# Routing weights of a mixture-of-experts kernel brought to the partitions by DMA instead of by one-hot matmuls

**Trace summary.** How to read it: one execution, slowest core, us unless ns; L and a number is a source line. 1 busy time by engine, 2 the same in 40 slices (tenths; PEclk the granted TensorE clock), 3 DMA queues, 4 the chain that set the end, 5 groups by cost and what they waited for, 6 DMA issues and landing times.

```text
span 835.4 us, 14188 instructions
## 1 busy us (share of the span) xinstructions
PE 782.3 (94%) x5088; PEld 574.1 (69%) x5088; DVE 534.7 (64%) x1172; ACT 313.2 (37%) x548; POOL 244.6 (29%) x149
## 2 busy tenths in 40 slices
PE   8888999899899989799999998999999999898998
PEld 4567888345578866588888886788887333347887
DVE  5787644777578555445655666775556688467754
ACT  1234443555443222333444433333331465513331
POOL 2614442400043444402222201343441300024441
PEclk9999999999999999999999999999999999999999
DMA  9801655000223104511111001222212000002220
GB/s 330 212 17 41 100 84 63 1 2 2 100 76 95 29 16 82 203 39 51 51 50 54 10 1 39 78 93 94 79 53 77 1 1 2 2 25 77 89 63 26
DMA packets 23140, 52.36 MB, mean 63 GB/s; under 512 B 3251, under 2 KB 7731, under 8 KB 23091
## 3 DMA queue, kind: packets, MB, share of 16 engines
q1 hardware_dynamic: 23091, 51.71, 22.2%
HBM read 49.01 MB, written 2.49 MB: 62 GB/s over the span
## 4 chain that ended last, share of the span: by engine, by line
PE 72%; DVE 12%; ACT 4%; issue 4%; POOL 4%; DMA 3%; SPq 2%; DVEq 0%; POOLq 0%; ACTq 0%
PE ps L1018 23%; PE ps L1029 12%; PE ps L2132 3%; PE ps L2095 3%; PE ps L2121 3%; PE ps L1412 2%; PE ps L161 2%; PE ps L1463 2%; PE ps L2048 2%; PE ps L2049 2%; PE ps L2050 2%; PE ps L1443 2%; PE ps L1002 1%; DMA l3x_q_stack<-l3x_m_turned 1%; DVE l2a_mix_top L2292 1%
## 5 line engine op out<-in xcount | busy, mean ns | idle before, releaser
L336 POOL TENSOR_TENSOR norm_rstd<-norm_var,minus_half 128x4 f32<-128x4 f32 (+1 forms) x10 | 11.2, 1118 | 230.0 <-DVE norm_var L385 209.9
L2175 POOL TENSOR_TENSOR l2a_w_rest<-l2a_w,l2a_w_top 128x1536 fp32r<-128x1536 f32 (+1 forms) x16 | 38.0, 2375 | 130.8 <-ACT l2a_w_top L2201 115.2
L1144 POOL TENSOR_TENSOR l2f_w_rest<-slots,l2f_w_top 128x768 fp32r<-128x768 f32 x25 | 47.9, 1918 | 64.9 <-ACT l2f_w_top L1076 54.5
L161 PE MATMUL ps<-zero_bf 128*128 128x512 bf16 x242 | 63.6, 396 | 2.9 <-POOL ones_row L190 2.9
L1564 DVE TENSOR_REDUCE l3x_top<-ps 128x1 f32<-128x512 f32 x64 | 43.1, 690 | 10.9 <-PE ps L1412 10.8
L1564 DVE TENSOR_REDUCE l1x_top<-ps 128x1 f32<-128x384 f32 x64 | 38.8, 622 | 16.1 <-PE ps L1416 15.8
L2286 DVE COPY l_kT<-ps 128x384 f32<-128x384 f32 x32 | 16.4, 552 | 42.7 <-PE ps L2107 42.7
L161 PEld LDWEIGHTS ps<-zero_bf 128*128 128x128 bf16 x242 | 23.3, 101 | 29.1 <-issue 5.2
L1144 POOL TENSOR_TENSOR l0f_w_rest<-slots,l0f_w_top 128x768 fp32r<-128x768 f32 x16 | 31.6, 1981 | 37.0 <-ACT l0f_w_top L1076 35.5
L1144 POOL TENSOR_TENSOR l3f_w_rest<-slots,l3f_w_top 128x768 fp32r<-128x768 f32 x16 | 30.6, 1920 | 38.8 <-ACT l3f_w_top L1076 32.9
L1018 PE MATMUL ps<-h_top,l2f_w_top 128*128 128x512 f32 x100 | 39.8, 398 | 0.3 <-POOL l2f_w_rest L1144 0.3
(11 more groups left out here) (466 smaller groups left out, 2380.0 us busy)
## 6 DMA issues: line engine op xcount, KB each, us to landing
slots<-in_moe_w SPq DMA_DIRECT2D x55, 384.0 KB, 3.1
l2a_w<-in_l2a_w SPq DMA_DIRECT2D x8, 768.0 KB, 4.5
k_stack<-in_fp_w SPq DMA_DIRECT2D x8, 384.0 KB, 12.4
k_stack<-l0x_k_bounce SPq DMA_DIRECT2D x12, 256.0 KB
l2a_w<-in_l2a_w SPq DMA_DIRECT2D x8, 256.0 KB, 3.0
z<-in_fp_s SPq DMA_DIRECT2D x4, 384.0 KB
k_stack<-in_fp_s SPq DMA_DIRECT2D x4, 384.0 KB
l0x_k_bounce<-l0x_k_parts SPq DMA_DIRECT2D x3, 512.0 KB, 5.0
```

Source lines behind the costliest of these rows:

```text
L161: nc.tensor.matmul(c.ps[:, bank, :], c.zero_bf[:, 0:P], c.zero_bf[:], start=True, stop=True, skip_group_check=True)
L1144: nc.gpsimd.tensor_tensor(w_rest[:, slot, :], slots[:, slot, :], w_top[:, slot, :], ALU.subtract)\
L2175: nc.gpsimd.tensor_tensor(w_rest[:, slot, lo:hi], w[:, slot, lo:hi], w_top[:, slot, lo:hi], ALU.subtract).then_inc(cut.sem, 2)
```

**Timings so far.**

| what | value |
|---|---|
| median of 3 runs | 839.55 us (837.21 to 839.81) |
| the profiled execution, its own time | 837.18 us |
| its span in the profile | 835.4 us |
| PE busy | 94% of the span |
| DVE, ACT, POOL busy | 64%, 37%, 29% |
| chain that ended last, by engine | PE 72%, DVE 12%, ACT 4%, issue 4%, POOL 4%, DMA 3% |
| of that chain, L1018 (gate, up) and L1029 (down) | 23% and 12% |
| SP's DMA queue | 51.71 MB, 22.2% of 16 engines' span |

**Reference program.**

```
logits = t @ gate_w.T
probs = softmax(logits)
topv, topi = top_k(probs, 6)
topv = topv / sum(topv)
cw = zeros((T, E)).at[arange(T)[:, None], topi].add(topv)
g = einsum('td,eid->eti', t, eg_w)
u = einsum('td,eid->eti', t, eu_w)
hh = silu(g) * u
routed = einsum('eti,edi,te->td', hh, ed_w, cw)
shared = silu(t @ sg_w.T) * (t @ su_w.T) @ sd_w.T
out = x + routed + shared
```

**Modification.** The weights stay float32. `weightT` becomes a float32 tile with E + 1 rows, and DVE's split into three parts (four steps) goes; the turn and the copy work on float32. The tiles 0 and 1 of a stage still get their weights from PE, now by float32 matmuls with a selector of two tiles' width that ACT widens from bf16 ahead of the norm's evacuations. For the tiles from 2 on, SP writes `weightT` to memory (`bounce`), waits for it, and reads for each tile the rows of its experts back, each row spread over the partitions that belong to the expert, into one of four slots of a new SBUF tile `routing`. There are two such DMAs for every tile, with 16 to 112 partitions each. SP's program is written out instead of looped, and its loads from tile 6 on stand behind the write to memory and alternate with the reads. DVE writes its first product over the up part in PSUM instead of in SBUF, and its second product reads that and the weights from SBUF. Since the up bank is now read until the second product, gate_up(j) waits for the second product of tile j-2.

```diff
-        self.R = 3 * (E + 1)
+        self.R = E + 1
...
-        self.parts = sb("parts", [P, TT, 3, E + 1], BF16)
...
     def turn(self, pe):
         pe.wait_ge(self.split.sem, self.split.at(1))
         for t in range(TT):
-            last = self.nc.tensor.transpose(self.turned_bf[0:self.R, t * P:(t + 1) * P],
-                                            self.parts[:, t].rearrange("p a e -> p (a e)"), self.c.ident_bf[:])
+            last = self.nc.tensor.transpose(self.turned_ps[0:self.R, t * P:(t + 1) * P], self.work["weight"][:, t, :],
+                                            self.c.ident[:])
         last.then_inc(self.turned.sem, 1)
...
-        self.nc.scalar.copy(self.c.weightT[0:self.R, :], self.turned_bf[0:self.R, 0:T]).then_inc(self.kept.sem, 1)
+        self.nc.scalar.copy(self.c.weightT[0:self.R, :], self.turned_ps[0:self.R, 0:T]).then_inc(self.kept.sem, 1)
...
-        settle(dve, own, V.scalar_tensor_tensor(out=weight[:, :, 0:E], in0=prob[:], scalar=self.gate,
-                                                in1=inv[:].unsqueeze(2).broadcast_to([P, TT, E]), op0=ALU.mult,
-                                                op1=ALU.mult))
+        weighted = V.scalar_tensor_tensor(out=weight[:, :, 0:E], in0=prob[:], scalar=self.gate,
+                                          in1=inv[:].unsqueeze(2).broadcast_to([P, TT, E]), op0=ALU.mult, op1=ALU.mult)
         if name == "l3":
+            settle(dve, own, weighted)
             es = c.rows[:, ROW["expert_scale"]:ROW["expert_scale"] + E]
-            settle(dve, own, V.tensor_tensor(weight[:, :, 0:E], weight[:, :, 0:E],
-                                             es.unsqueeze(1).broadcast_to([P, TT, E]), ALU.mult))
-        settle(dve, own, V.tensor_copy(parts[:, :, 0, :], weight[:]))
-        settle(dve, own, V.tensor_tensor(rest[:], weight[:], parts[:, :, 0, :], ALU.subtract))
-        settle(dve, own, V.tensor_copy(parts[:, :, 1, :], rest[:]))
-        V.tensor_tensor(parts[:, :, 2, :], rest[:], parts[:, :, 1, :], ALU.subtract).then_inc(split.sem, 1)
+            weighted = V.tensor_tensor(weight[:, :, 0:E], weight[:, :, 0:E], es.unsqueeze(1).broadcast_to([P, TT, E]),
+                                       ALU.mult)
+        weighted.then_inc(split.sem, 1)
...
-            selected = sb("sel", [P, J * P], BF16)
-            sel_loaded = sem("sel_loaded", 16)
+            selected, selected_bf = sb("sel", [32, 2 * P]), sb("sel_bf", [32, 2 * P], BF16)
+            sel_loaded, sel_widened = sem("sel_loaded", 16), sem("sel_widened", 1)
+            bounced, first_routed = sem("weights_bounced", 16), sem("first_routed", 2)
+            routing = sb("routing", [P, SLOTS, T])
+            per, experts = MOE[name][2], MOE[name][1]
+            E1 = experts + 1
+            bounce = nc.dram_tensor(f"{name}_routing_bounce", [E1, T], F32, kind="Internal").ap()
+            routed = [sem(f"routed{i}", 32 * len(range(i + 4 * int(i < 2), J, SLOTS))) for i in range(SLOTS)]
...
-            sp.dma_start(selected[:].bitcast(U16), d["sel"][:, MOE_AT[name] * P:(MOE_AT[name] + J) * P])\
-                .then_inc(sel_loaded.sem, 16)
-            def load(j, slot):
+            sp.dma_start(selected_bf[0:E1].bitcast(U16), d["sel"][0:E1, MOE_AT[name] * P:(MOE_AT[name] + 2) * P])                .then_inc(sel_loaded.sem, 16)
+
+            def load(j):
                 sp.wait_ge(rest_ready.sem, rest_ready.at(j - SLOTS + 1))
-                src = d["moe_w"][bass.ds(j + MOE_AT[name], 1)].rearrange("a p n -> p (a n)")
-                sp.dma_start(slots[:, slot, :], src).then_inc(loaded[slot].sem, 16)
-            repeat(sp, SLOTS, J, SLOTS, load)
+                sp.dma_start(slots[:, j % SLOTS, :], d["moe_w"][MOE_AT[name] + j]).then_inc(loaded[j % SLOTS].sem, 16)
+
+            def route(j):
+                if j >= SLOTS + 2:
+                    sp.wait_ge(multiplied.sem, multiplied.at(3 * (j - SLOTS) + 2))
+                owner = [min(u // per, experts) for u in range(j * P, (j + 1) * P)]
+                cuts = [p for p in range(1, P) if owner[p] != owner[p - 1]]
+                bounds = [0] + (cuts if cuts else [P // 2]) + [P]
+                for lo, hi in zip(bounds, bounds[1:]):
+                    row = bounce[owner[lo]:owner[lo] + 1, :]
+                    sp.dma_start(routing[lo:hi, j % SLOTS, :], row.broadcast_to([hi - lo, T]))\
+                        .then_inc(routed[j % SLOTS].sem, 16)
+            for j in (4, 5):
+                load(j)
+            sp.wait_ge(router.kept.sem, router.kept.at(1))
+            sp.dma_start(bounce, c.weightT[0:E1]).then_inc(bounced.sem, 16)
+            sp.wait_ge(bounced.sem, bounced.at(16))
+            for j in (2, 3):
+                route(j)
+            for j in range(6, J):
+                load(j)
+                route(j - 2)
+            for j in (J - 2, J - 1):
+                route(j)
...
-            def routing(j, slot):
-                if later(j, 2):
-                    pe.wait_ge(multiplied.sem, multiplied.at(j * 3 - 4))
-                nc.tensor.matmul(ps[:, 6 + slot % 2, :], selected[:, bass.ds(j * P, P)], c.weightT[:],
-                                 start=True, stop=True).then_inc(routed.sem, 1)
+            def first_routing(j):
+                nc.tensor.matmul(ps[:, 6 + j, :], selected[0:E1, j * P:(j + 1) * P], c.weightT[0:E1],
+                                 start=True, stop=True).then_inc(first_routed.sem, 1)
...
                     pe.wait_ge(acted.sem, acted.at(j - 1))
-                    pe.wait_ge(multiplied.sem, multiplied.at(j * 3 - 5))
+                    pe.wait_ge(multiplied.sem, multiplied.at(j * 3 - 4))
...
             def step(j, phase):
                 gate_up(j + 2, (phase + 2) % SLOTS)
-                if not fp4:
-                    routing(j + 2, (phase + 2) % SLOTS)
                 down(j, phase)
...
-                pe.wait_ge(sel_loaded.sem, sel_loaded.at(16))
-                routing(0, 0)
-                routing(1, 1)
+                pe.wait_ge(sel_widened.sem, sel_widened.at(1))
+                first_routing(0)
+                first_routing(1)
                 step(0, 0)
                 repeat(pe, 1, J - 2, SLOTS, step)
...
+                act.wait_ge(sel_loaded.sem, sel_loaded.at(16))
+                nc.scalar.copy(selected[0:E1], selected_bf[0:E1]).then_inc(sel_widened.sem, 1)
                 norm.scalar(act)
                 router.exponentials(act)
...
-                product = acted_buf[:, phase % SLOTS, :]
-                V.tensor_tensor(product, product, ps[:, bank_of(j, p) + 1, :], ALU.mult).then_inc(multiplied.sem, 1)
+                slot, up = phase % SLOTS, ps[:, bank_of(j, p) + 1, :]
+                product = up if later(j, 2) else acted_buf[:, slot, :]
+                V.tensor_tensor(product, acted_buf[:, slot, :], up, ALU.mult).then_inc(multiplied.sem, 1)
                 dve.wait_ge(multiplied.sem, multiplied.at(j * 3 + 1))
-                dve.wait_ge(routed.sem, routed.at(j + 1))
-                V.tensor_tensor(hidden[:, p, :], product, ps[:, 6 + p, :], ALU.mult).then_inc(multiplied.sem, 1)
+                if later(j, 2):
+                    done = 32 * int(slot >= 2) + (j - slot) * (32 // SLOTS)
+                    dve.wait_ge(routed[slot].sem, routed[slot].at(done))
+                    weights = routing[:, slot, :]
+                else:
+                    dve.wait_ge(first_routed.sem, first_routed.at(j + 1))
+                    weights = ps[:, 6 + j, :]
+                V.tensor_tensor(hidden[:, p, :], product, weights, ALU.mult).then_inc(multiplied.sem, 1)
...
-        c.floor, c.routers, c.weightT = sb("floor", [P, 16, 16]), sb("routers", [P, KT, 32]), sb("weightT", [P, T], BF16)
+        c.floor, c.routers, c.weightT = sb("floor", [P, 16, 16]), sb("routers", [P, KT, 32]), sb("weightT", [32, T])
```

More of the change, by code:

```diff
@@ L766, in __init__ @@
             self.work.update(above=spare)
-        self.work.update({n: sb(n, [P, TT, E + 1]) for n in ("weight", "rest")})
+        self.work.update(weight=sb("weight", [P, TT, E + 1]))
         self.group_top, self.group_rank, self.square = sb("group_top", [P, TT, 4]), sb("group_rank", [P, TT, 4]), sb("square", [P, D])
-        self.parts = sb("parts", [P, TT, 3, E + 1], BF16)
         self.rw, self.rms = sb("rw", [P, KT, E]), sb("rms", [P, TT])
@@ L777, in __init__ @@
         self.scores = c.ps[:, 6, 0:TT * E].rearrange("p (t e) -> p t e", t=TT)
-        self.turned_bf = c.ps[:, 7, :].bitcast(BF16)
+        self.turned_ps = c.ps[:, 7, :]
     def score(self, pe):
@@ L818, in vector @@
         top, total, inv, ms = (self.work[n] for n in ("top", "total", "inv", "ms"))
-        above, weight, rest = (self.work[n] for n in ("above", "weight", "rest"))
+        above, weight = (self.work[n] for n in ("above", "weight"))
         square = self.square
         centered, expd, group_top, group_rank = self.centered, self.expd, self.group_top, self.group_rank
```

(3 more changed lines are left out.)

**Forecast.** The prediction took PE, busy 94% of the span, as the bound. From the profiled 837.2 us, -11.1 for steady tiles and +3.8 for stage starts and ends gave 829.9; 831.0 was forecast, range 827.3 to 836.0.

**After the run.** The edit saved 0.52% of the run time.

The changed kernel takes **834.73 us** (median of four runs, 834.37 to 835.73) against 839.68 for the kernel before in the same comparison: a ratio of 0.9948 with a 95% interval of 0.9925 to 0.997. The profiled execution took 834.37, with a span of 832.6, so it is compared with the span of 835.4 before: 2.8 us less.

A forecast was written before the change was run, and what follows sets the result against it.

The forecast's parts named there:

- late tiles: Stage starts: first routed tiles land late or a start costs more, up to 2 us per stage; 832 to 836, chance 0.14.
- a slow stretch: On PE: some 8 matmuls at the 1.2 GHz clock level cost 1.8 us; one more was allowed for in the range.
- the case that was given 0.68: Whole kernel: the main forecast, steady tiles gain and stage starts cost as worked out, 829 to 833 us, chance 0.68.
- Term 1: Steady tiles of l1, l2, l3: 49 tiles lose a routing matmul of 0.227 us each, -11.1 us.
- The covers: Steady tiles: idle time or other work hides DVE, ACT and POOL's cut, SP's issues and DMA traffic, at price 0.
- the first rival: Ahead of gate_up(j+2): another chain holds the period at 4.46, giving 841.0 or 843.4 us, slower; chance 0.05.
- The first routed tile: Tile 2's weights through memory arrive in time with 2.9 us left, 1.0 in l2 if its bounce uses one engine.
- Term 2: Stage starts and ends: float32 routings, turns and ACT's copy cost +3.8 us, bounds 1 and 6.
- The clock: PE at half clock: shifted work may add or lose one slow stretch, +-1.8 us, inside the range; no chance given.
- The wait ahead of gate_up(4) of l1: PE idle ahead of gate_up(4), waiting for tile 2's second product, was named as a sign of being wrong.
- The stage ends: Last tile of each stage: DVE's four steps lose cover from the removed routing matmul, 0.1 per stage, +0.3 us.
- The conversion: Profiled execution to median: the sum gave 829.9, or 832.2 with the 2.4 us shift; 831.0 was put between.

The follow-up runs named there:

- no_routing: The kernel before the change with the routing matmuls of tiles 2 and later left out and nothing added; 827.59 us, ratio 0.9893.
- rows128: The changed kernel with each stage's first float32 routing matmuls on all 128 partitions, the added rows zeros; 830.37 us, ratio 0.9908.
- the twins: Two changed kernels issuing each first float32 routing matmul twice, one on 9 or 17 partitions, the other on 128; 843.87 and 834.02 us.
- bf16_late_pool: The changed kernel with tiles 0 and 1 routed by three-part bf16 matmuls on 128 partitions, POOL's cut waiting for the split; 829.78 us, ratio 0.9915.
- rows128_again: A repeat of rows128, the changed kernel with its first float32 routings on 128 partitions; 831.51 us, ratio 0.9923.
- bf16_late_pool_l3: bf16_late_pool with l3's turns moved between the two halves of gate_up(1), as l1 has them; 830.97 us, ratio 0.9931.
- few_rows_x2: The changed kernel with each first float32 routing matmul issued twice, on 9 or 17 partitions; 843.87 us, ratio 1.0077.
- bf16_first: The changed kernel with tiles 0 and 1 routed by three-part bf16 matmuls on 128 partitions, POOL cutting once the weight is written; 839.89 us, ratio 1.002.

**Why the prediction was right, and where it missed.**

- **The size.** The direction was right and the value inside the range, but the gain was over-forecast: 8.6 us from the median shown, 4.9 measured; 7.3 between the profiled executions, 2.8 measured. The range held it because it had been widened for late tiles or a slow stretch, which is not the case that was given 0.68.
- **Term 1 (-11.1)** was right to the tenth: 49 x (4.46 - 4.233), a period of 4.233 in two stages, and 11.1 by the spans of no_routing. The two readings it came from, the routing's link on the chain and the stage that has none, were the right ones; the duration of the routing's own record was not used.
- **The covers** held: DVE, ACT and POOL, SP's issues, the DMA traffic and the first routed tile. The product in PSUM is 0.70 us as taken. The margin of POOL's cut became 1.2 (1.3 was said). The load took SP 0.3 to 0.6 us a tile and the two reads 0.9 to 1.1, within the 1.8. The margin of the second product at the old period, given as 3.7 in the first rival, was 4.5 (its end in the tile of the earlier trace rows, 574.45, to 578.97); nothing hung on it.
- **The first routed tile.** The bounce in l1 with 9 rows was over 1.5 us after its issue (SP's next issue, 242.37 to 243.84), the one in l2 with 17 rows after 2.8 (534.75 to 537.58), the one in l3 with 9 again after 1.5 (763.11 to 764.57). A read landed after 3.5 us in the median (2.7 to 5.9). Tile 2's second product began in l2 at 542.2, without a wait. The Trainium skill, "DMA: Bandwidth & Descriptors", section "Why a DMA increments its semaphore by 16 and not by 1", spreads a DMA over the largest number of engines up to 16 that divides its slowest dimension, 9 for 9 rows and 1 for 17; the trace agrees in direction, with 1.4 us more for 17 rows where the prediction's estimate for one engine was 1.9.
- **Term 2 (+3.8)** is the step that was mis-sized. Its mechanism was right: routings of 1.91, 1.98 and 2.28 us in place of 0.45 and 0.61, turns 0.1 longer, the copy 0.30. Of the 3.8, 3.5 are the starts. With the clock kept (rows128) they come out at 3.6 + 0.3 = 3.9. But in the changed kernel they took 6.7 + 0.3 = 7.0. The 3.1 us between these two are gate_up(2) at the 1.2 GHz level, 13.3 us in the three stages for 9.15 in rows128, and 0.5 on the routings of l1 and l2, less 1.5 that l3 won by chance, since its slow stretch inside gate_up(0, 1) (7.24 before) was absent (5.72). The routings themselves came out above their bound of 1.3: 1.5 more in l1, 1.4 in l3.
- **The clock** stood in the prediction as +-1.8 us, "may add or lose one", as if shifted work met slow stretches by accident. It is a cost with one sign, tied to what the float32 routings are: 11 of 15 against 0 of 12, and 9.85 us between the twins. The price of one stretch, 1.8, was right (4.55 - 2.80 = 1.75). There were up to three of them, one behind each pair of routings.
The Trainium skill, "TensorE: Matmul & The Clock Gate", Part 1, lets the count of cold matmuls vary from run to run. The trace agrees for l2 of the changed kernel (4.24 in one execution, 3.04 in another), but that alone gives no reason why the twins should differ, and they do: the slowest of ten runs with 128 partitions, 837.51, is below the fastest of five with few rows, 839.95.
- **A wait that was missed.** The prediction weighed the wait for the second product in steady tiles only. Gate_up(2) waits for tile 0's, though tiles 0 and 1 keep their product in SBUF and don't need it. In the change the second routing covers it nearly; the gap of 0.68 us in bf16_late_pool is its size without that cover. The wait ahead of gate_up(4) of l1, which the prediction named as a sign of being wrong, shows in rows128_again, bf16_late_pool and bf16_late_pool_l3, where PE stood still 0.3 us for tile 2's second product (in rows128_again DVE L1222 ends at 251.98, gate_up(4) starts at 252.11). A count of 3j - 5 for tiles 2 and 3 would remove it; that was not tried.
- **The stage ends** (+0.3) cost nothing visible. The +1.28 of `l3x_k_bounce` is no part of the change: the same transfer took 3.76 us in no_routing and 2.62 in few_rows_x2.
- **The conversion** to a time: the profiled execution of before lay 2.4 under its median, the one of after 0.4 under its own. So the spans differ by 2.8 (-11.1 + 6.7 + 0.3 + 1.3), the medians by 4.9, and the 831.0, put between the two bases, was 3.7 too low.

What is open: why few rows let the granted clock fall, and what the fall needs besides, since 4 of 15 stages escaped and two stages of bf16_first fell into it with 128 partitions and idle time. Whether a bf16 few-row routing would do the same was not run. Of the 6.5 us that the added parts cost beside no_routing, 3.7 went with the rows; the other 2.8 stand against 3.9 by the profiles, a difference below what these medians can tell.

**What to carry to other kernels.**

Price a removed matmul by its link on the chain and by a stage that lacks it; both gave 0.227 us here, and 49 of them came back whole. A new small matmul at a place where PE is the bound costs its own time and may cost the clock of what follows: where it uses few partitions, try it zero-filled to 128, which cost PE nothing here (1.72 us for 1.91 in l1, 1.98 both ways in l3) and saved 3.4 to 3.7 us inside a group. Before a wait of POOL is moved earlier, look which short operations of a critical chain will then run beside it on SBUF.

**What was not expected of the hardware.**

- Two float32 routings with 9 or 17 partitions, 1.9 to 2.3 us of them, are followed by a granted clock of 0.50 in 11 of 15 stages, in l1 with PE busy throughout; with 128 partitions in 0 of 12.
- DVE operations of 36 columns took 1.7 us in place of 0.2 beside POOL's cut. With the clock that fell behind them they make most of the 10 us between the medians of bf16_first and bf16_late_pool (in different groups; ratios 1.002 and 0.9915). With a PSUM operand the second product of the steady tiles stays at 0.69.
